# Two attention and two feed-forward layers on one core: key sums and differences on VectorE, rotated queries packed in 24 units of 128 rows

## The edit

VectorE makes both k_sum and k_dif. Batch 0's pair stands ahead of the opening of the attention, those of batches 1 to 3 in the attention's first step; GpSimd makes none.

Four heads have 4 x 96 rows in each half, and these are packed in three units of 128 rows: head 0 with rows 0 to 31 of head 1, then the rest of heads 1 and 2, then head 3 with rows 0 to 31 of head 2. So 24 units replace 32, with four buffers, a table of 128 rows in two variants, and weights packed to match; 16 outputs of two heads each replace 32 of one. An output takes a product over one full unit and one over the unit shared by both.

```diff
@@ -43,7 +43,7 @@
 AHEAD = 2
 MAX_AT = [0, 1, 3, 4, 6, 7, 9, 10]
 NEGATE_AT = 11
-KEY_SUMS_AT = [(0, 1), (0, 4), (1, 1)]
+KEY_PAIRS_AT = [4, 5, 8, 9, 11, 12]
 ROW_AT = 3
...
 ROUND = 1.5 * 2.0 ** 23
+HG = H // 4
+PT = 3
+UNITS = HG * TH * PT
+PAIR_OUTS = HG * TH * 2
+TABLE_OF = (0, 1, 0)
+A2_COLS = 6 * D
...
         r_n = sb("r_n", [P, TT, C])
-        r_w = sb("r_w", [P, 8448])
+        r_w = sb("r_w", [P, 9216])
+        zeros = sb("zeros", [P, A2_COLS], BF16)
...
 
-        a_w1 = [r_w[0:DH, 4096 + 2048 * n:6144 + 2048 * n].bitcast(BF16).rearrange("p (h a d) -> p h a d", h=H, a=2)
-                for n in range(2)]
+        a_w1 = [r_w[:, 4096 + 1536 * n:5632 + 1536 * n].bitcast(BF16).rearrange("p (g c) -> p g c", c=A2_COLS) for n in range(2)]
         b_w = r_q2[:, 6144:7168].rearrange("p (h d) -> p h d", h=H)
 
         m_w = [r_ctx[:, 4096 + 2048 * n:6144 + 2048 * n].bitcast(BF16).rearrange("p (c h d) -> p c h d", c=CC, h=H)
                for n in range(2)]
-        wqc = r_ctx[:, 0:6144].bitcast(BF16).rearrange("p (h a c q) -> p a c h q", h=H, a=2, c=CC)
+        wqc = r_ctx[:, 0:6144].bitcast(BF16).rearrange("p (g a c n q) -> p g a c n q", g=HG, a=2, c=CC, n=2)
...
 
 
-        qrot = pr[0:DH, 0:2, :].rearrange("p a (n s) -> p (a n) s", s=SEQ)
-
-        rot_t = [m.rearrange("p (k t) -> p k t", k=4) for m in (r_w[0:DH, 0:2048], r_w[0:DH, 2048:4096], r_ctx[0:DH, 6144:8192])]
-
-        def rot_parts(n, a):
-
-            return rot_t[n % 3][:, 2 * a + 1, :].bitcast(BF16).rearrange("p (b t) -> p b t", b=2)
-
+        qrot = pr[:, :, :].rearrange("p a q -> p (a q)").rearrange("p (m k s) -> p m k s", m=2, k=4)
+
+        rot_t = [m.rearrange("p (k t) -> p k t", k=4) for m in (
+            r_w[:, 0:2048], r_w[:, 2048:4096], r_w[:, 7168:9216], r_ctx[:, 6144:8192])]
+
+        def rot_parts(u, a):
+
+            return rot_t[u % 4][:, 2 * a + 1, :].bitcast(BF16).rearrange("p (b t) -> p b t", b=2)
+
+        def completes(u):
+
+            return {0: None, 1: 2 * (u // PT), 2: 2 * (u // PT) + 1}[u % PT]
 
...
             return max((m for m in range(n) if prep_bank(l, m) == prep_bank(l, n)), default=None)
+
+        def gates_under(h):
+
+            return -(-2 * CC * 4 * DQ * (h // 4 + 1) // 2 // FF0)
+
+        def packed(h, part, src):
+
+            src = src[:, 0:2 * DQ].rearrange("p (c n q) -> p c n q", c=CC, n=2)
+            dst = wqc[:, h // 4, part]
+            pieces = {0: [(0, 0, DH)], 1: [(DH, 0, DH)], 2: [(2 * DH, 32, D), (2 * P + DH, 0, 32)], 3: [(2 * P, 0, DH)]}
+            return [(dst[:, :, :, at:at + n], src[:, :, :, lo:lo + n]) for at, lo, n in pieces[h % 4]]
 
         def split(l, n):
...
 
-            sp.wait_ge(q_mm[1], H * TH)
-            sp.wait_ge(q_rot_low[1], H * TH)
+            sp.wait_ge(q_mm[1], PAIR_OUTS)
...
                                     ALU.mult, ALU.max).then_inc(w_sum, 1)
-
-            def key_differences(l):
-                pool.wait_ge(q_mm[l], H * TH)
-                for b in range(BATCH):
-                    one, other = halves(b)
-                    nc.gpsimd.tensor_tensor(k_dif[:, b * PK:b * PK + PK], one, other, ALU.subtract).then_inc(kd_set[l], 1)
...
 
-            pool.wait_ge(k_high, len(KV_GROUPS))
-            key_differences(0)
             exponentials_low(0)
 
 
             def rotated_low(n, a):
                 high, low = (rot_parts(n, a)[:, p, :] for p in range(2))
                 pool.wait_ge(q_rot_high[a], n + 1)
-                nc.gpsimd.tensor_tensor(low, rot_t[n % 3][:, 2 * a, :], high, ALU.subtract).then_inc(q_rot_low[a], 1)
-
-            for n in range(H * TH):
+                nc.gpsimd.tensor_tensor(low, rot_t[n % 4][:, 2 * a, :], high, ALU.subtract).then_inc(q_rot_low[a], 1)
+
+            for n in range(UNITS):
                 pool.wait_ge(q_prod, 2 * n + 1)
-                nc.gpsimd.tensor_tensor(rot_t[n % 3][:, 0, :], rot_t[n % 3][:, 0, :], rot_t[n % 3][:, 1, :],
+                nc.gpsimd.tensor_tensor(rot_t[n % 4][:, 0, :], rot_t[n % 4][:, 0, :], rot_t[n % 4][:, 1, :],
                                         ALU.add).then_inc(q_sum[0], 1)
                 if n >= 1:
                     rotated_low(n - 1, 1)
                 rotated_low(n, 0)
-            rotated_low(H * TH - 1, 1)
-
-            key_differences(1)
+            rotated_low(UNITS - 1, 1)
+
             exponentials_low(1)
 
...
                     dst = n_w[0][:, 2 * g:2 * g + 2, :]
                     src = src.rearrange("p (h c) -> p h c", h=2)
                 else:
-                    act.wait_ge(h_q, DQ * CC * (g + 1) // FF0 + 1)
-                    dst = wqc[:, 0, :, g, :]
-                    src = src[:, 0:2 * DQ].rearrange("p (c q) -> p c q", c=CC)
+                    act.wait_ge(h_q, gates_under(g))
+                    pieces = packed(g, 0, src)
+                    for dst, src in pieces[:-1]:
+                        nc.scalar.activation(dst, src, ACT.Copy)
+                    dst, src = pieces[-1]
...
             def queries1():
-                for n in range(H * TH + 3):
-                    if n >= 3:
-                        m = n - 3
-                        query_high(1, m)
-                        nc.scalar.activation(query_cols(q2, m // TH, m % TH)[0:D],
-                                             bank(4 + m % 4)[0:D, :].rearrange("p (b s) -> p b s", b=2),
-                                             ACT.Copy).then_inc(q_copy[1], 1)
-                    if n < H * TH:
+                def output(m):
+                    act.wait_ge(q_mm[1], m + 1)
+                    h, th = 4 * (m // 2 // TH) + 2 * (m % 2), m // 2 % TH
+                    even, odd = (bank(4 + m % 4)[n * D:n * D + D, :].rearrange("p (b s) -> p b s", b=2) for n in range(2))
+                    nc.scalar.activation(query_cols(q1, h, th)[0:D], even, ACT.Copy)
+                    nc.scalar.activation(query_cols(q2, h, th)[0:D], even, ACT.Copy).then_inc(q_copy[1], 1)
+                    nc.scalar.activation(query_cols(q1, h + 1, th)[D:P], odd, ACT.Copy)
+                    nc.scalar.activation(query_cols(q1, h + 1, th)[0:D], odd, ACT.Copy)
+                    nc.scalar.activation(query_cols(q2, h + 1, th)[0:D], odd, ACT.Copy).then_inc(q_copy[1], 1)
+
+                for u in range(UNITS + 3):
+                    if u >= 3 and completes(u - 3) is not None:
+                        output(completes(u - 3))
+                    if u < UNITS:
                         for a in range(2):
 
-                            act.wait_ge(q_sum[a], n + 1)
-                            nc.scalar.activation(rot_parts(n, a)[:, 0, :], rot_t[n % 3][:, 2 * a, :],
+                            act.wait_ge(q_sum[a], u + 1)
+                            nc.scalar.activation(rot_parts(u, a)[:, 0, :], rot_t[u % 4][:, 2 * a, :],
                                                  ACT.Copy).then_inc(q_rot_high[a], 1)
 
...
-                    for j in range(2):
-                        for a in range(2):
-                            at = (2 * j + a) * P
-                            last = pe.matmul(out[0:DH, at:at + P], qrT[:, 2 * g + j, a * DH:a * DH + DH],
-                                             twice(krT[l][:, 2 * g + j, :]), start=True, stop=True)
+                    h, half = 4 * (g // 2), g % 2
+                    pe.matmul(out[:, 0:A2_COLS], identb[:, :], zeros[:, :], start=True, stop=False, skip_group_check=True)
+                    blocks = [(0, 0, DH, 0), (1, 0, 32, DH), (1, 32, D, 0), (2, 32, D, D), (2, 0, 32, DH), (3, 0, DH, 0)]
+                    for n, (j, lo, rows, to) in enumerate(blocks):
+                        last = pe.matmul(out[to:to + rows, n * D:n * D + D],
+                                         qrT[:, h + j, half * DH + lo:half * DH + lo + rows], krT[l][:, h + j, :],
+                                         start=False, stop=True, skip_group_check=True)
...
-                def rotated(n):
-                    h, out = n // TH, bank(4 + n % 4)
-                    w_high, w_low = ([w[:, h, a, :] for a in range(2)] for w in a_w1)
-                    parts = [rot_parts(n, a) for a in range(2)]
-                    if n >= 4:
-                        pe.wait_ge(q_low[1], n - 3)
-                        pe.wait_ge(q_copy[1], n - 3)
+                def output(m):
+                    q, out = m // 2, bank(4 + m % 4)
+                    if m >= 4:
+                        pe.wait_ge(q_low[1], 2 * (m - 3))
+                        pe.wait_ge(q_copy[1], 2 * (m - 3))
+                    g = q // TH
                     for a in range(2):
-                        pe.wait_ge(q_rot_high[a], n + 1)
-                        pe.matmul(out, w_high[a], parts[a][:, 0, :], start=a == 0, stop=False)
-                        pe.matmul(out, w_low[a], parts[a][:, 0, :], start=False, stop=False)
-                        pe.wait_ge(q_rot_low[a], n + 1)
-                        last = pe.matmul(out, w_high[a], parts[a][:, 1, :], start=False, stop=a == 1)
```

(133 more changed lines are left out.)

## The computation

```python
def _L1_xattn_ref(hidden_q, kv_c, Wq, w_kc_q, w_kc_kv, W_qr, W_kr, Wo):
    B, S, L = (2, 128, 128)
    DIM_Q, H, K, D_C, D_CQ, R = (256, 16, 128, 64, 192, 64)
...
    q_hk = (hidden_q @ Wq.T).reshape(Bv, Sv, H, K)
    q_big = jnp.einsum('bshk,hkq->bshq', q_hk, w_kc_q)
    sin_q, cos_q = _rope_tables(Sv, D_CQ)
    q_big = _apply_rope(q_big, sin_q[None, :, None, :], cos_q[None, :, None, :])
    sin_k, cos_k = _rope_tables(Lv, D_C)
    kv_r = _apply_rope(kv_c, sin_k[None], cos_k[None])
    q_r = jnp.einsum('bshq,hqr->bhsr', q_big, W_qr)
    k_r = jnp.einsum('bld,hdr->bhlr', kv_r, W_kr)
    scores = jnp.einsum('bhsr,bhlr->bhsl', q_r, k_r)
    attn = jax.nn.softmax(scores, axis=-1)
    ctx_c = jnp.einsum('bhsl,bld->bhsd', attn, kv_r)
    ctx_lat = jnp.einsum('bhsd,hkd->bhsk', ctx_c, w_kc_kv)
    ctx = ctx_lat.transpose(0, 2, 1, 3).reshape(Bv, Sv, H * K)
    return ctx @ Wo.T
```

## The kernel as it stood

| what | value |
| --- | --- |
| median of 3 runs | 1512.6 us (1502.39 to 1514.82) |
| profiled execution: its own time, its span | 1501.58 us, 1499.3 us |
| mean granted TensorE clock | 0.975 |
| busy share: TensorE, its weight loads, VectorE, ScalarE, GpSimd | 92%, 60%, 64%, 67%, 52% |
| TensorE's first and VectorE's first work for the rotated queries | 707.84 us, 710.74 us |
| last GpSimd addition and low part of that stage end | about 837.5 us |
| first bound of the second attention starts on TensorE | 840.7 us |
| key sum on VectorE x8: least, median, most | 0.56, 0.57, 1.12 us |
| key difference on GpSimd x8: least, median, most | 1.70, 1.74, 2.23 us |
| copy of a query, 64x512, on VectorE before the key differences start | 0.29 us |
| DMA issue to landing: the table qrot, 384 KB; x, 1024 KB | 3.0 us; 6.0 us |

### Profiler output for the unedited kernel

The page is one execution under the profiler, slowest core; times in us unless marked ns, Lnnn a source line. Parts: engine busy times, 40 slices in busy tenths (PEclk is TensorE's granted clock), DMA queues, the critical chain, the costliest instruction groups (busy, mean ns, idle before and its releaser), DMA issues.

```text
span 1499.3 us, 47422 instructions
## 1 busy us (share of the span) xinstructions
PE 1382.6 (92%) x15599; PEld 893.7 (60%) x15842; DVE 966.2 (64%) x2718; ACT 1008.1 (67%) x1807; POOL 782.9 (52%) x708
## 2 busy tenths in 40 slices
PE   6996999999999999767999899999999999879998
PEld 6642666666666667545455366666666666755554
DVE  6469555555555554888999755555555555575565
ACT  2454888888888885464555788888888888641111
POOL 5001666666666665000999666666666667630000
PEclk9998999999999999889999899999999999989999
DMA  9020000000000003100000100000000000300000
GB/s 292 1 85 0 2 1 0 0 0 0 0 0 0 0 0 119 80 1 12 0 1 1 59 2 0 0 0 0 0 0 0 0 0 1 126 0 1 1 14 15
DMA packets 5857, 30.56 MB, mean 20 GB/s; under 512 B 841, under 2 KB 2889, under 8 KB 3625
## 3 DMA queue, kind: packets, MB, share of 16 engines
q1 hardware_dynamic: 5796, 29.70, 5.7%
HBM read 28.65 MB, written 1.05 MB: 20 GB/s over the span
## 4 chain that ended last, share of the span: by engine, by line
POOL 47%; issue 21%; PE 17%; DVE 10%; ACT 2%; POOLq 1%; DMA 1%; SPq 0%; DVEq 0%; ACTq 0%
POOL r_w L391 38%; POOL r_w L402 4%; PE psum L1039 2%; PE psum L1040 2%; POOL r_w L406 2%; POOL r_ctx L402 2%; PE psum L1038 2%; PE psum L1071 1%; DMA r_w<-in_kcos 1%; POOLq L390 1%; PE psum L1074 1%; PE psum L1073 1%; DVE pr L1148 1%; PE psum L730 1%; POOL r_ctx L406 1%
## 5 line engine op out<-in xcount | busy, mean ns | idle before, releaser
L391 POOL TENSOR_TENSOR r_w<-pr 128x512 bf16<-128x512 f32 x512 | 533.4, 1043 | 293.1 <-ACT pr L535 275.2
L535 ACT ACTIVATE pr<-psum 128x512 f32<-128x512 f32 x768 | 458.1, 597 | 90.9 <-PE psum L872 53.8
L893 PE MATMUL psum<-v,r_w 128*128 (+2 forms) x3328 | 379.5, 192 | 0.0
L889 PE MATMUL psum<-v,pr 128*128 (+1 forms) x3072 | 354.6, 193 | 2.3 <-DVE r_ctx L1201 1.3
L891 PE MATMUL psum<-v,pr 128*128 (+1 forms) x3072 | 350.4, 193 | 0.0
L889 PEld LDWEIGHTS psum<-v,pr 128*128 128x128 bf16 x3072 | 288.5, 97 | 91.7 <-issue 18.7
L872 PE MATMUL psum<-r_q,k 65*128 (+2 forms) x832 | 316.9, 381 | 20.0 <-issue 9.7
L891 PEld LDWEIGHTS psum<-v,pr 128*128 128x128 bf16 x3072 | 283.8, 97 | 76.8 <-issue 0.4
L893 PEld LDWEIGHTS psum<-v,r_w 128*128 128x128 bf16 (+1 forms) x3328 | 307.0, 98 | 0.0
L1171 DVE CUSTOM_DVE_ANT_0 r_w<-psum,r_w 128x401 bf16<-128x401 f32 x512 | 294.3, 577 | 0.0
L524 ACT ACTIVATE r_w<-psum 128x401 bf16<-128x401 f32 x512 | 259.3, 508 | 19.0 <-PE psum L846 11.0
(11 more groups left out here) (250 smaller groups left out, 2349.2 us busy)
## 6 DMA issues: line engine op xcount, KB each, us to landing
r_q<-in_wq SPq DMA_DIRECT2D x2, 2048.0 KB, 21.3
r_q<-in_kcq SPq DMA_DIRECT2D x2, 1536.0 KB, 21.0
r_w<-in_ff SPq DMA_DIRECT2D x3, 1024.0 KB, 8.4
r_q<-in_down SPq DMA_DIRECT2D x2, 1088.0 KB, 10.7
r_w<-in_gate SPq DMA_DIRECT2D x2, 1056.0 KB, 6.1
r_q<-in_up SPq DMA_DIRECT2D x2, 1056.0 KB, 6.7
r_ctx<-in_wo SPq DMA_DIRECT2D x1, 2048.0 KB, 31.6
r_q<-in_wo SPq DMA_DIRECT2D x1, 2048.0 KB, 12.4
```

The lines of the kernel that those rows point to most:

```text
L391: nc.gpsimd.tensor_tensor(exp_low[0:rows, slot, :], exp_f[slot][0:rows], exp_high[slot][0:rows], ALU.subtract).then_inc(low_pool[l], 1)
L535: nc.scalar.activation(exp_f[SLOT_OF[t]][0:ROWS[t]], psum[0:ROWS[t], BANK_OF[t], :], ACT.Exp).then_inc(exp_done[l], 1)
L889: pe.matmul(psum[:, 4, at:at + V1], high, vt[:, 0:V1], start=t == 0 and j == 0, stop=False, skip_group_check=True)
L893: last = pe.matmul(psum[:, 4, at:at + V1], low, vt[:, 0:V1], start=False, stop=t == LT - 1, skip_group_check=True)
```

## Expected

TensorE was to limit the rotated-query stage, closely followed by VectorE and GpSimd. Gains of 17 us there and 3.5 from the keys, less 1.5 for packed weights, made 19 us: 1493.6 us, between 1481 and 1502.

## Timing with the edit

Faster: a run takes 1.0% less time than it did.

The changed kernel takes 1494.84 us (median of 6 runs, 1488.33 to 1506.67), beside 1513.01 us before (6 runs, 1502.39 to 1515.12). The ratio is 0.9896, 95% interval 0.9851 to 0.9942: about 1% faster, or 16 us of 1513, and by the interval 9 to 23 us.

What follows compares the result with a forecast made beforehand.

Steps and rivals of the forecast that it cites:

- all three terms of the sum: 17 us gained in the rotated-query stage, 3.5 us gained by the keys, 1.5 us lost to packed weights.
- Matmuls: Rotated queries on TensorE: 480 matmuls instead of 576 at 0.213 us each, 102 us instead of 123.
- 3 us of stalls: Rotated queries: 3 us added because VectorE and GpSimd follow TensorE closely and work comes unevenly, two outputs for three units.
- The wider instruction: Rotated queries: durations of 96 rows kept at 128; GpSimd then needs at most 98 us, VectorE 99.
- The table of 1024 KB: Rotated queries: grown from 384 KB, loading in 6.0 us, it lands about 1 us after VectorE now starts.
- The packed weights: First feed-forward layer: four more copies each on ScalarE and VectorE, about 1.5 us lost.
- The keys: Key differences leave GpSimd: about 2.4 us back from layer 0's copies, near 1 us per opening; together about 3.5 us gained.
- the first step: Each attention's first step: six VectorE operations, 3.4 us, go where it has gaps; 0.5 us a layer charged.
- the strongest rival: Rotated queries: hand-over exposed every third unit, triple 16 us instead of 13, no stage gain; 1518 us, slower given 0.03.

## Review

### Why the prediction was right, and where its steps missed

**The main cause.** The forecast was 1493.6 us, 19 us less, mostly because three engines filled the stretch of rotated queries and packing takes a quarter of the units from all of them. The time came to 1494.84 us, and the main cause was this one: with 24 units of 128 rows TensorE has 480 matmuls instead of 576, and the stretch took 115.45 us instead of 130.48. With the packing alone the kernel needed 1356.5 us from the end of layer 0's queries to the end, against 1367.6 us before and 1356.7 us with the whole change; with the keys moved alone it needed 1367.8 us. The packing is the gain. The move of the keys is worth little: by the stages that the change acts on, 0.1 us alone (1.3 gained in layer 0's attention, 0.2 lost at the hand-over to the second, 1.0 lost in that) and about 1.3 us on top of the packing (1.2 and 0.9 gained, 0.8 lost). The timed runs with the keys moved alone leave it up to 0.6% (ratio 0.9937 to 1.0).

**How close the sum was.** Less close than the medians, which are 18 us apart. Behind the untouched beginning the traces differ by 10.9 us, of which 9.1 lie in the stages that the change acts on: 15.0 us gained in the rotated queries, 3.9 lost in the feed-forward layer, 2.4 lost at the hand-over, 1.2 gained in layer 0's attention and 0.8 lost in layer 1's. The interval of the ratio holds 9 to 23 us. The end of layer 0's queries came 8 to 10 us later in the other five profiles than in that of the kernel before, over nearly the same code, and 29 later runs of the kernel before had a median of 1504.15 us, 9 us under the 1513.01 beside the change. So the medians' agreement with 19 us is largely luck: by this trace all three terms of the sum were too good, and one cost stood in none.

**Matmuls (forecast 21 us less, with 3 us of stalls).** The count was right and the rest was a miss of kind. The stretch gained 15.0 us, not 17; with the packing alone it gained 16.6, since in the changed kernel's trace its last matmuls ran at the lower clock (starts 0.42 us apart instead of 0.21, a granted clock of 0.54), which cost 1.5 us. The 3 us were meant for waits on VectorE and GpSimd, but TensorE's idle time in the stretch is only 115.6 - 113.2 = 2.4 us in all, less than the 3.7 us before. The loss is TensorE's own.
**The wider instruction (assumed to cost as much at 128 rows as at 96).** Right for the products and subtractions: 1219 against 1216 ns on VectorE, 1378 against 1362 ns on GpSimd. VectorE's addition, put at 0.77 us, took 0.88 to 0.97 us on the mean; its shortest is 0.73 us at either width.

**The table of 1024 KB (forecast 1 us late).** It cost nothing. It landed 4.9 us after its issue, not 6.0. VectorE's first product did wait for it last, but came 2.9 us after TensorE's first matmul, as before.

**The packed weights (forecast 1.5 us for eight more copies).** The copies were free: from the first matmul for the packed Q weights to the first for the rotated queries it took 33.5 us, 34.0 before. What cost was not in the sum, TensorE's own part in the other folded weights: 32 float32 matmuls with 128 output columns (8.2 us) became 48 with 64 and 8 that write zeros (11.2 + 2.6 us), in the half of the layer where TensorE is busy nearly all the time (6.3 to 6.5 of 7 us before, 6.9 to 7.0 after). The layer grew by 3.9 us with the change, 3.5 with the packing alone and 0.8 with the keys alone. A part of that is clock: the windows show 0.76 from 661 to 668 us where before it was 1.00, and eight matmuls took 3.55 us there, 2.14 elsewhere in the same trace. With the wide matmuls put together, a later change of order in the rotated queries that leaves this layer alone, the clock stayed at 1.00 in that part and the layer grew by 2.1 us, or 1.3 us against the kernel with the keys alone, which has this layer as before. So the packed weights cost about 1.3 to 2.1 us, near the forecast 1.5 though on TensorE and not through the copies; spells of the lower clock cost the rest.

**The keys (forecast 3.5 us gained).** Layer 0's attention gained 1.2 us and layer 1's lost 0.8 us. The openings got 1 us shorter, as forecast, and the slow copies beside GpSimd went. The term that was mis-sized is the first step: six operations were put at 0.57 us each, 3.4 us in VectorE's gaps, for a loss of 0.5 us. They took 0.58, 1.42, 1.41, 0.91, 2.34 and 0.56, together 7.2 us, and the first step grew from 15.2 to 17.5 us, of which the next gave back 0.5: a loss of 1.8 us a layer. The notice had been in the profile that the forecast itself used: beside GpSimd's key differences a copy took 1.40 us instead of 0.29. Moving an operation from GpSimd to VectorE did not end the contention while GpSimd does something else. With the same six put in the attention's opening instead, where GpSimd is idle, each took 0.57 us; that kernel was no faster (1505.39 us), since its openings grew by 2.2 and 2.7 us. The Trainium skill, page "SBUF — State Buffer", section "Who interferes with whom", says that a VectorE instruction with two SBUF inputs contends with a GpSimd instruction that reads SBUF; the operation of 2.34 us, ending just after two GpSimd subtractions, agrees with it.

**The hand-over (not in the sum; the strongest rival had one at every third unit).** TensorE's gap before the second attention grew from 2.37 to 4.79 us, with the packing alone to 5.67, where VectorE's key sum took 1.95 us beside GpSimd's key differences. The last output now has two heads and ScalarE's five copies of 0.59 us stand in a row before VectorE's last subtraction; before it was two copies. Packing makes each piece of the pipeline bigger, and its end is paid once in full. Inside the stretch the hand-over stayed hidden: TensorE waited there 2.4 us in all.

### What to carry to other kernels

Packing units of 96 rows into full units of 128 paid here on three engines at once, since their instructions took about as long at either width; in the rotated queries TensorE went from 126.9 to 113.2 us busy, VectorE from 122.6 to 98.6 and GpSimd from 124.7 to 94.0, and only ScalarE stayed (67.5 and 69.0). Price it by instructions per engine, then look for what the packing adds at the seams: mixed widths on TensorE, more preparation, a longer last piece. When matmuls with 128 and with 64 columns of weights share an accumulation, put those of one width together. Two profiles whose beginnings differ should be compared stage by stage, not by their spans, and a shift of 10 us needs either many runs or a trace read from a common point. Look at the granted clock of each stage before a difference of 1 or 2 us is put down to the code: one spell of the lower clock cost 0.9 to 1.5 us in several of these stages.

### What the runs showed of the hardware

A change between 128 and 64 columns of weights, at 128 rows, cost TensorE about 0.09 us, four times an output; a change between 128*96 and 96*128 cost nothing (starts 0.21 to 0.23 us apart). The cost showed as weight loads whose wait ended in "issue" (16.4 us, 39 times) and not as a wait for an engine. VectorE's 128x801 operation with both inputs in SBUF took 0.57 us alone and up to 2.34 us beside GpSimd. In all five other profiles TensorE reached its higher speed in the first stage later than in that of the kernel before, whatever the code; in one of them the granted clock stood at 1.00 from 20 to 130 us and the eight float32 matmuls at 59.29 us still took 2.08 us, so there the matmuls' own length tells the speed and the recorded clock does not:

```profile
59.29 2.08 PE L752 MATMUL psum<-r_q 128*128 128x128 f32 x8
```
